# Attention scores on four row groups in four PSUM banks, in a kernel of patch tokens, fused attention and routed experts

### What does this kernel compute?

```python
h = concat([patches(x) @ W_tok, txt], axis=1)               # 64 x 102 x 256
# attention, 16 heads of 16
u = layernorm(h)
x_norm = layernorm(u) * ln_w + ln_b
q = l2norm(split_heads(x_norm @ Wq))
k = l2norm(split_heads(x_norm @ Wk))
v = split_heads(u @ Wv)
align = einsum('bhtd,bhsd->bhts', q, k)
resonance = sigmoid((align - THRESH) * SHARP)
modulation = resonance * (q @ gq)[..., :, None] * (k @ gk)[..., None, :]
h = h + merge_heads(einsum('bhts,bhsd->bhtd', modulation, v)) @ Wo + bo
# experts, two of eight per token
h = h + experts(layernorm(h), top2(layernorm(h) @ Wg), gelu)
```

### What was edited?

- Scores: the tile `bS` has four PSUM banks where it had two. The scores of one sequence are issued together, 16 products that go around four row groups; both sigmoids of the sequence wait for all of them.
- Banks: turned queries and keys go to the bank of the turned rows (`bT`), and so do the expanded gates; contexts go to the bank of the values (`bVC`). The waits that guard the shared banks are added.
- The gates of both sequences are expanded together ahead of the collapses, and copied by one ScalarE instruction in place of two.
- The normalised rows `x1` are made by ScalarE (scale and bias) in the slot behind, where VectorE made them at the end of the slot; VectorE makes the bias.
- The order of the work in a slot differs on TensorE, ScalarE and VectorE; the ScalarE copy of `odd_qT` has one buffer where it had two.

```diff
-        bT, bQK0, bQK1, bV, bKT, bC = [pb(n) for n in ("bT", "bQK0", "bQK1", "bV", "bKT", "bC")]
-        bS = ctx.enter_context(nc.psum_tensor("bS", [P, 2, 512], F32))
+        bT, bQK0, bQK1, bVC = [pb(n) for n in ("bT", "bQK0", "bQK1", "bVC")]
+        bS = ctx.enter_context(nc.psum_tensor("bS", [P, 4, 512], F32))
...
-        qkT_ps = bKT[:, 0:2 * KC * N].rearrange("p (c n) -> p c n", c=2 * KC)
+        qkT_ps = bT[:, 0:2 * KC * N].rearrange("p (c n) -> p c n", c=2 * KC)
...
-                def scores(pair, b, half):
+                def scores(pair, b):
 
                     n = 2 * pair + b
                     pe.wait_ge(q["qkT_ready"], n + 1)
-                    if late(n, 1) or half:
-                        pe.wait_ge(q["sig_ready"], 2 * n + half)
+                    if late(n, 1):
+                        pe.wait_ge(q["sig_ready"], 2 * n)
                     for c in range(KC):
                         for odd in range(2):
-                            for u in range(2):
-                                first = 2 * HD * (2 * half + u)
-                                rows = slice(first, first + HD * (1 + odd))
-                                mm = nc.tensor.matmul(bS[0:N, u, (2 * c + odd) * N:(2 * c + odd + 1) * N], qkT[rows, b, KC + c, :],
-                                                      (odd_qT if odd else qkT)[rows, b, c, :], start=True, stop=True)
+                            for g in range(4):
+                                rows = slice(2 * HD * g, 2 * HD * g + HD * (1 + odd))
+                                mm = nc.tensor.matmul(bS[0:N, g, (2 * c + odd) * N:(2 * c + odd + 1) * N], qkT[rows, b, KC + c, :],
+                                                      odd_qT[rows, c, :] if odd else qkT[rows, b, c, :], start=True, stop=True)
                                 if c == KC - 1 and odd:
                                     mm.then_inc(q["score_done"], 1)
+
+                def expand_gates():
+
+                    pe.wait_ge(q["gate_q_ready"], a + 1)
+                    pe.wait_ge(q["x1T_lo"], min(s, SLOTS))
+                    pe.wait_ge(q["qkT_ready"], 2 * a + 2)
+                    for b in range(PAIR):
+                        for kc in range(KC):
+                            mm = nc.tensor.matmul(xT_ps[:, b, kc, :], gate_q[0:N, b].rearrange("n h d -> n (h d)")[:, kc * P:(kc + 1) * P],
+                                                  m.ident_f[0:N, 0:N], start=True, stop=True, skip_group_check=True)
+                    mm.then_inc(q["gates_done"], 1)
...
+                def keep_x1(b):
+                    n = s - 1
+                    if b == 0:
+                        act.wait_ge(q["x1_shift_ready"], n + 1)
+                        if late(n, 1):
+                            act.wait_ge(q["x1T_done"], n)
+                    ins = nc.scalar.activation(x1[0:N, b], h[0:N, n % 2, b], ACT.Identity, bias=mv[0:N, 0, b, 0:1], scale=ln_scale[0:N, b:b + 1])
+                    if b == PAIR - 1:
+                        ins.then_inc(q["x1_ready"], 1)
...
-                    for b in range(PAIR):
-                        ins = v.tensor_scalar(x1[0:N, b], h[0:N, s % 2, b], mv[0:N, 0, b, 0:1], ln_scale[0:N, b:b + 1], ALU.subtract, ALU.mult)
-                    ins.then_inc(q["x1_ready"], 1)
```

More of the change, by code:

```diff
@@ L496, in fusion_attention @@
         qkT = sb("qkT", [P, PAIR, 2 * KC, N], F32)
-        odd_qT = sb("odd_qT", [P, PAIR, KC, N], F32)
+        odd_qT = sb("odd_qT", [P, KC, N], F32)
         ln_scale = sb("ln_scale", [P, PAIR], F32)
@@ L505, in fusion_attention @@
         v_pad = sb("v_pad", [P, PAIR, HALF, 3, HD], F32)
-        cg = sb("cg", [P, KC, N], F32)
+        cg = sb("cg", [P, PAIR, KC, N], F32)
         cT = sb("cT", [P, PAIR, KC, N], F32)
@@ L533, in fusion_attention @@
         rank_ps, count_ps = lambda n: bQK1[:, 0:PAIR * n * W], lambda n: bQK1[:, GB * W:(GB + 1) * W]
-        names = """x1_ready x1T_done x1T_hi x1T_lo qk_done v_done v_copied sq_ready inv_ready
-            qn_ready qkT_done qkT_ready score_done sig_ready gate_ready gate_q_ready x2_shift_ready vgate_ready
+        names = """x1_shift_ready x1_ready x1T_done x1T_hi x1T_lo qk_done v_done v_copied sq_ready inv_ready
+            qn_ready qkT_done qkT_ready score_done sig_ready gate_ready gate_q_ready gates_done x2_shift_ready vgate_ready
             col_done cg_ready c_ready wo_done h2_ready x2_ready xln_stored x2T_done x2T_ready lg_done
@@ L650, in turn @@
                     pe.wait_ge(q["qn_ready"], n + 1)
-                    if late(n, 1):
+                    if b == 0:
+                        pe.wait_ge(q["x1T_lo"], min(s - 1, SLOTS))
+                        if ok(ROUTE + 1, SLOTS):
+                            pe.wait_ge(q["lg_read"], r)
+                    else:
                         pe.wait_ge(q["qkT_ready"], n)
@@ L675, in collapse @@
                     if b == 0:
-                        pe.wait_ge(q["gate_q_ready"], pair + 1)
-                    if late(n, 1):
-                        pe.wait_ge(q["c_ready"], n)
[L679 to L683, removed]
+                        pe.wait_ge(q["vgate_ready"], pair + 1)
+                        if has_p:
+                            pe.wait_ge(q["v_copied"], 2 * p + 2)
+                        elif has_o:
+                            pe.wait_ge(q["h2_ready"], o + 1)
+                    else:
+                        pe.wait_ge(q["c_ready"], n)
                     pe.wait_ge(q["sig_ready"], 2 * n + 2)
@@ L687, in collapse @@
                             for j in range(4):
-                                mm = nc.tensor.matmul(bC[32 * j:32 * j + 32, c * N:(c + 1) * N], v_pad[0:N, b, 4 * c + j, odd:odd + 2, :].rearrange("n x d -> n (x d)"),
+                                mm = nc.tensor.matmul(bVC[32 * j:32 * j + 32, c * N:(c + 1) * N], v_pad[0:N, b, 4 * c + j, odd:odd + 2, :].rearrange("n x d -> n (x d)"),
                                                       sig[0:N, b, j // 2, j % 2, 2 * c + odd, :], start=odd == 0, stop=odd == 1, skip_group_check=True)
@@ L708, in project_v @@
                         pe.wait_ge(q["h2_ready"], o + 1)
-                    product(bV[0:N, 0:D + 2 * HEADS], p % 2, b, m.w_hi, m.w_lo, slice(2 * D, QKV))
-                    nc.tensor.matmul(bV[0:N, D:D + 2 * HEADS], m.ones[:, 0:N], m.bias_rows[:, GATE_AT:OUT_AT], start=False, stop=True,
+                    product(bVC[0:N, 0:D + 2 * HEADS], p % 2, b, m.w_hi, m.w_lo, slice(2 * D, QKV))
+                    nc.tensor.matmul(bVC[0:N, D:D + 2 * HEADS], m.ones[:, 0:N], m.bias_rows[:, GATE_AT:OUT_AT], start=False, stop=True,
                                      skip_group_check=True).then_inc(q["v_done"], 1)
@@ L716, in slot @@
                     project_qk(0)
[L717 to L721, removed]
                 if has_a:
-                    scores(a, 0, 0)
+                    turn(1)
+                    scores(a, 0)
                 if s in place_in:
@@ L733, in slot @@
                     pe.wait_ge(q["v_copied"], 2 * min(p, SLOTS))
-                    if late(o, 1) and not has_p:
-                        pe.wait_ge(q["h2_ready"], o)
-                    nc.tensor.matmul(bV[0:N, :], m.ones[:, 0:N], m.bias_rows[:, OUT_AT:BIASES].unsqueeze(1).to_broadcast([P, PAIR, D]), start=True, stop=False,
+                    pe.wait_ge(q["c_ready"], 2 * o + 2)
+                    nc.tensor.matmul(bVC[0:N, :], m.ones[:, 0:N], m.bias_rows[:, OUT_AT:BIASES].unsqueeze(1).to_broadcast([P, PAIR, D]), start=True, stop=False,
                                      skip_group_check=True)
-                    pe.wait_ge(q["c_ready"], 2 * o + 2)
                     for b in range(PAIR):
-                        mm = exact(bV[0:N, b * D:(b + 1) * D], cT, b, m.w_out, slice(0, D), first=False)
+                        mm = exact(bVC[0:N, b * D:(b + 1) * D], cT, b, m.w_out, slice(0, D), first=False)
                     mm.then_inc(q["wo_done"], 1)
-                if has_a:
-                    scores(a, 0, 1)
+                if ok(1, SLOTS):
+                    pe.wait_ge(q["x1_ready"], s)
+                    if has_a:
+                        pe.wait_ge(q["qkT_ready"], 2 * a + 2)
+                    elif late(s, 2):
+                        pe.wait_ge(q["x1T_lo"], s - 1)
+                    transposes(x1, q["x1T_done"])
                 if has_p:
                     project_qk(1)
+                    project_v(0)
                 if has_a:
-                    turn(1)
-                    collapse(a, 0)
-                    scores(a, 1, 0)
+                    scores(a, 1)
+                    expand_gates()
+                if has_p:
+                    project_v(1)
                 if has_r:
@@ L752, in slot @@
                     pe.wait_ge(q["x1T_lo"], min(s, SLOTS))
+                    if has_a:
+                        pe.wait_ge(q["cg_ready"], a + 1)
+                    elif late(r, 1):
+                        pe.wait_ge(q["lg_read"], r)
```

(92 more changed lines are left out.)

### Where does the old version spend its time?

The page is one execution under the profiler, slowest core; times in us unless marked ns, Lnnn a source line. Parts: engine busy times, 40 slices in busy tenths (PEclk is TensorE's granted clock), DMA queues, the critical chain, the costliest instruction groups (busy, mean ns, idle before and its releaser), DMA issues. The chain is left out here.

```text
span 1274.1 us, 37863 instructions
## 1 busy us (share of the span) xinstructions
PE 1171.3 (92%) x12445; PEld 984.1 (77%) x12446; DVE 850.8 (67%) x2881; ACT 583.1 (46%) x1191; POOL 444.8 (35%) x357
## 2 busy tenths in 40 slices
PE   6479999999999999993399999999999999999885
PEld 5357888888787888772288888888888888888774
DVE  6768888888888888867355555555555555555453
ACT  4256666666666666651133333333333333333232
POOL 0000006060505060526344544544444444445432
PEclk9779999999999999995599999999999999999998
DMA  8312334343324243211023223232223232232321
GB/s 269 115 54 81 87 88 90 88 90 90 86 91 89 89 90 99 51 46 21 18 43 50 45 41 50 46 49 45 43 48 49 46 50 41 45 50 46 47 35 23
DMA packets 78751, 83.65 MB, mean 66 GB/s; under 512 B 26067, under 2 KB 69011, under 8 KB 78646
## 3 DMA queue, kind: packets, MB, share of 16 engines
q1 hardware_dynamic: 51718, 51.80, 15.1%
q0 software_dynamic: 25120, 28.80, 14.6%
q10 hardware_dynamic: 1808, 1.64, 0.4%
HBM read 51.74 MB, written 30.38 MB: 64 GB/s over the span
## 5 line engine op out<-in xcount | busy, mean ns | idle before, releaser
L1292 ACT ACTIVATE act_f<-bH,b 128x256 f32<-128x256 f32 (+1 forms) x472 | 190.5, 454 | 390.4 <-PE bH L1269 379.9
L1269 PE MATMUL bH<-xT,w_ffn_hi 128*128 128x256 bf16 (+1 forms) x1888 | 297.8, 266 | 1.7 <-DVE xT L1328 1.7
L892 POOL DMA_INDIRECT table_rows<-entry,slot_i x128 | 149.6, 1169 | 418.6 <-issue 209.5
L1209 POOL DMA_INDIRECT out_rows<-y,to_id x109 | 180.2, 1653 | 305.2 <-DVE y L1345 153.6
L1334 DVE CAST act_hi<-act_f 128x512 bf16<-128x512 f32 (+1 forms) x236 | 95.9, 406 | 262.3 <-ACT act_f L1292 257.6
L1269 PE MATMUL bH<-xT,w_ffn_lo 128*128 128x256 bf16 (+1 forms) x944 | 247.6, 265 | 0.0
L1256 PE MATMUL bY<-w_ffn_hi,act_hi 128*128 x872 | 237.9, 273 | 0.1
L1256 PE MATMUL bY<-w_ffn_lo,act_hi 128*128 x872 | 237.7, 273 | 0.0
L1256 PE MATMUL bY<-w_ffn_hi,act_lo 128*128 x872 | 237.7, 273 | 0.0
L1269 PEld LDWEIGHTS bH<-xT,w_ffn_hi 128*128 x1888 | 176.6, 98 | 25.4 <-issue 2.3
L1335 DVE TENSOR_TENSOR act_lo<-act_f,act_hi 128x512 bf16<-128x512 f32 (+1 forms) x236 | 153.8, 652 | 8.1
(11 more groups left out here) (215 smaller groups left out, 2042.5 us busy)
## 6 DMA issues: line engine op xcount, KB each, us to landing
w_stage<-in_w_ffn SPq DMA_DIRECT2D x32, 512.0 KB
out_rows<-h SPq DMA_DIRECT2D x32, 204.0 KB
xln_rows<-x SPq DMA_DIRECT2D x32, 204.0 KB
h<-in_txt SPq DMA_DIRECT2D x32, 154.0 KB
h_again<-in_txt SPq DMA_DIRECT2D x32, 154.0 KB
pat<-in_patches SPq DMA_DIRECT2D x12, 384.0 KB, 5.8
table_rows<-entry,slot_i POOLq DMA_INDIRECT x128, 2.7
x<-xln_rows,from_id POOLq DMA_INDIRECT x109, 2.8
```

What stands on the lines that cost most here:

```text
L892: nc.gpsimd.indirect_dma_start(dram["table"], bass.IndirectOffsetOnAxis(ap=slot_i[0:N, b, i:i + 1], axis=0), entry[0:N, b, i, :], None).th ...
L1209: nc.gpsimd.indirect_dma_start(dram["out"], bass.IndirectOffsetOnAxis(ap=to_id[:, k % 2, h:h + 1], axis=0), y[:, k % 2, h], None, compute_ ...
L1269: mm = nc.tensor.matmul(bH[b][:, f * TILE:f * TILE + P * row_parts(u)], lhs, xT[:, at, p, kc, 0:P * row_parts(u)], start=i == 0, stop=i == ...
L1292: ins = nc.scalar.activation(act_f[:, 2 * b + f, cols], bH[b][:, f * TILE:f * TILE + P * row_parts(u)], ACT.Gelu, bias=m.b1[:, bass.ds(e * ...
```

### How fast was the old version?

| | before |
|---|---|
| time, median of 3 runs | 1277.69 us (1276.59 to 1278.3) |
| the profiled execution's own time | 1275.94 us |
| its span | 1274.1 us |
| TensorE busy | 1171.3 us (92%) |
| VectorE busy | 850.8 us (67%) |
| ScalarE busy | 583.1 us (46%) |
| GpSimd busy | 444.8 us (35%) |

### Did it help?

Slower: a run takes 0.71% more time than it did.

The kernel took 1286.88 us (median of 4 runs, 1283.78 to 1287.7) against 1277.16 us before: ratio 1.0071, 95% interval 1.0052 to 1.0089. It is slower, by 9.7 us, where 42 us were to be saved. The profiled execution took 1287.7 us, its span is 1285.9 us.

The account below looks back on a forecast made before the run. TensorE was taken to bound the fusion stage (15.7 us a slot), with VectorE next; with both wanting 13.7 to 13.8 us, a slot of 14.4 us saves 1.3 x 32 = 42 us, giving 1236 us, range 1215 to 1258.

Parts of the forecast that it names:

- Scores on four row groups run side by side: Fusion stage, TensorE: 16 score products sized like a collapse, 1.80 - 0.84 = 0.96 us less per sequence, 1.9 per slot.
- TensorE alone would need 13.8 us a slot: Fusion stage: TensorE's slot of 15.7 us less 1.9 us of scores; TensorE alone would give 61 us saved.
- A slot of 14.4 us: Fusion stage: both engines want 13.7 to 13.8 us; slot taken as 14.4 us, 1.3 x 32 = 42 us saved.
- 12.8 us was the estimate: VectorE's busy time per fusion slot: 13.4 us before, about 12.8 without the norm rows, plus about 0.9 of gaps.
- The wait that the prediction did name: Fusion slot: second sequence's scores wait for both sigmoids of the first; a reason given for 14.4 us, not sized separately.
- The rival that the prediction named: Fusion stage: row groups not side by side, shared banks chain TensorE to ScalarE and VectorE; 1294 us; slower 0.08.

### Why was the prediction wrong?

The prediction was 1236 us with a range of 1215 to 1258; the kernel took 1286.88 us against 1277.16.

**Scores on four row groups run side by side: right.** Half a sequence's scores on two row groups had taken 0.90 us, a whole one 1.80; the estimate for four row groups was the 0.84 us of a collapse. With the clock at full speed four lines of 8 records start 0.26, 0.18 and 0.18 us apart and the next product follows 0.29 us behind, 0.91 us per sequence. The Trainium skill has this rule (TensorE: Matmul & The Clock Gate, "Part 3: Packing small matmuls — row/col tiling"): small products at different row positions of the array run at the same time, and a weight load overlaps products under way where its row group differs. The trace agrees on the products: four records in 0.18 us on two row groups before, eight on four after.

**TensorE alone would need 13.8 us a slot: right as a floor.** With the second contexts in a bank of their own, a plain slot took 13.80 us.

**A slot of 14.4 us, since two engines of 13.7 and 13.8 us overlap with small losses: this step failed.** It added up each engine's work and gaps, and allowed 0.6 us for what lies between. The new kernel's slots take 15.95 us. VectorE's work was sized well: 12.8 us was the estimate, and with the second contexts and the logits in other banks it was busy 12.6 us a slot. The wait that the prediction did name, of the second sequence's scores for the sigmoids of the first, ends no idle time of TensorE between 100 and 560 us.

The main missing part is another edge between the engines. The contexts of both sequences of a pair share PSUM columns, so the collapse of the second sequence waits until VectorE has multiplied the first context with its gates. That wait was there before, and cost nothing: the second collapse began 6.03 us behind the first, and VectorE's product began 2.4 to 4.2 us behind the first, 3.1 in the mean. The change put the collapses next to each other on TensorE, with the logits alone, 0.87 us, between them. The contexts now share a bank with the values, and the first collapse waits until both value projections have been copied out of it, so the projections that stood between the collapses come ahead of them; the second sequence's scores and the turned rows were moved ahead too. The prediction set no price on this new order.

On VectorE the change moved the product behind the whole inverse square root and behind the first normalised queries:

```diff
-                def first_context():
-
-                    for _ in range(5):
-                        yield True
-                    gate_collapse(a, 0)
...
                 if has_p:
                     normalise(0)
+                if has_a:
+                    gate_collapse(a, 0)
```

Measured from the first collapse it is nevertheless no later than before (1.8 to 3.5 us, 2.4 in the mean); but TensorE now needs it after some 1.7 us. So TensorE waits 0.5 us in most plain slots, 1.4 in one that chooses experts and 2.1 in one that places tokens, 32.8 us over 29 slots.

**The main cause.** It is the wait of the second collapse for VectorE's first context, together with what the clock does behind it. Giving the second contexts another bank, and nothing else, turned the 0.7% loss into a gain of 3.2% over the kernel before (1244.17 us, ratio 0.9682, 0.9618 to 0.9746). Exchanging two VectorE instructions, so that the context comes 0.6 us sooner, gave 1262.92 us. With the logits moved out of the shared bank as well the kernel took 1234.72 us at 14.34 us a slot, close to the slot and the time that the prediction had given the change as it stood. That it comes so close is partly chance: TensorE still waits 8.5 us there for the queries of the first turn, which the prediction's sum did not have either.

**The clock was not in the sum at all.** Before, TensorE was busy 477.2 of 480 us in this stage and the granted clock was 1.00. After the 1.40 us wait at 302.4 us the trace shows 0.50, which is 1.2 GHz, for 6.1 us: collapse, turns and a projection at about half speed. Filling the idle time with useless products, the wait kept, brought the clock back to 1.00 and the time to 1258.25 us: 28.6 us less than the new kernel, of the 52 us that lie between it (1286.88) and the one with both banks moved (1234.72).

**The rival that the prediction named was half right.** It had two parts. That four row groups would not run together was wrong. That shared PSUM columns would chain TensorE to VectorE came about, and its half a microsecond of wait is what most plain slots show. But such a slot is still 1.2 us shorter than before (14.39 against 15.55), thanks to the scores. The loss is in the slots around choosing and placing, 15.8 to 18.9 us.

**Another column in the same bank was not tried.** The Trainium skill (PSUM — Partial Sum Buffer, "PSUM bank collisions raise a hardware error") has it that two engines must be kept apart by bank and 32-partition quadrant, not by address; no run here shows it. That is why the run took another bank.

**What stays open.** The norm rows on ScalarE and the shared bank of turned rows and queries were not undone one by one; what they are worth is not known. No run put other work back between the two collapses on TensorE either; that their closeness makes the wait is read from the traces. Of the 9.7 us lost, the profiles place 4.6 of 11.8 behind the fusion stage, in code that is the same. There TensorE is busy 1.7 us longer and waits 2.9 us longer for the DMA of the gathered rows (36.7 against 33.8 us). The stretch scatters by 3 us among the four experiments, and no run was made to explain it.

### What carries over to other kernels?

When a change takes work off the busiest engine, the sum of each engine's busy time gives only a floor: for each wait that crosses engines, ask where the awaited instruction now stands in the other engine's fixed order and how far the waiting one has come forward. A PSUM buffer that two steps share makes such a wait; it costs nothing while the waiting engine has enough other work between the two steps. Here the change moved that work away, and the distance of the two steps went from 6.03 us to between 2.2 and 3.9, of which the wait is a part. And on TensorE price an idle gap with the clock behind it: here a gap of 1.4 us was followed by 6.1 us at half clock, and filling the gaps with useless products won 28.6 us.

### What did the runs show of the hardware?

A TensorE that was busy 12.5 of 13.1 us kept a granted clock of 1.00 around a gap of 0.5 us, while behind gaps of 1.4 to 2.1 us it mostly fell to 0.50 for several microseconds; that such short gaps would reach the clock was not expected. The gap does not decide it alone. In the new kernel the clock also fell behind a gap of 0.53 us (0.67 in the 3 us from 353.79 us on), and it stayed at 1.00 behind one of 1.39 us (434.59 us). With the second contexts in their own bank, the same gap of 1.49 us was followed once by 0.50 and once by 1.00 (span, busy us and instructions of PE, PEld, DVE, ACT, POOL, granted clock, DMA share, GB/s):

```profile
185.12:188.12 3.00, 3.00 (x10) 1.91 (x11) 2.93 (x10) 1.32 (x3) 2.39 (x3) 0.50 0.06 4
425.26:428.26 3.00, 3.00 (x43) 2.26 (x47) 2.93 (x10) 2.23 (x5) 2.32 (x3) 1.00 0.10 7
```

What decides between the two stays open. Four fp32 row groups gave the full factor of two over two row groups (eight records of 102 columns in 0.18 us against four).
